# A fused pre-norm graph-attention layer on eight cores: token t·128+p becomes p·8+t in every load, four value tiles and the late query blocks move between the first units

### What is the reference?

```python
h = relu(layernorm(x))                               # x: (8, 1024, 384) fp32
q, k, v = (split_heads(h @ W + b) for W, b in ...)   # 12 heads of 32
scores = q @ k^T / sqrt(32) + beta * adj             # adj: (8, 1024, 1024)
scores = where(adj > 0, scores, -9e15)
out = x + merge_heads(softmax(scores) @ v)
```

### What was edited?

Tile t of every tensor that is laid out by tokens now holds the tokens p·8+t, so that a partition's tokens lie side by side in memory; the contraction index of the weights goes as p·3+c in the same way. x comes in three loads instead of six, Wk and Wq in one each instead of two. The keys of the masks are put in the same order by strided views. The low parts of wk go from VectorE (two of three) to GpSimd. Eighteen of the 36 issues that stack K go from SyncE to GpSimd. Four value tiles instead of five are projected ahead of the first scores; the other four and the three Q1 blocks come one behind each of units 2 to 8, and the turns of the probabilities go one unit at a time up to unit 11. ScalarE writes a Q1 block out whole (`stage_full`), and GpSimd splits it.

```diff
-WARM_AFTER = (0, 7)
-X_TILES = ((0, 1), (1, 2), (2, 3), (3, TPH), (TPH, 6), (6, NT))
+WARM_AFTER = 2
+X_TILES = ((0, 2), (2, TPH), (TPH, NT))
-LATE_V = 2
+LATE_V = 4
+FIRST_LATE = NT - LATE_V
-    x_t = x.rearrange("(t p) d -> p t d", p=P)
+    x_t, out_t, adj_t_rows = (a.rearrange("(p t) d -> p t d", t=NT) for a in (x, out, adj))
...
+        def by_key(a):
+            return a[:].rearrange("p (k t) -> p t k", t=NT)
+        def by_tile(a):
+            return a[:].rearrange("p (t k) -> p t k", t=NT)
+        def v_bank(t):
+            return ps_t[2][:, 0, 0:D] if t % 2 and t < FIRST_LATE else ps_o[:, 0, 0:D]
...
@@ sync
+            def load_w(i, src, ld):
+                sp.dma_start(w_raw[i][:], src.rearrange("(p c) n -> p c n", c=KC)).then_inc(ld, DMA)
+            load_x(0)
+            load_x(1)
+            load_w(0, Wk, wk_ld)
+            load_w(1, Wq, wq_ld)
...
+            load_x(2)
+            load_w(2, Wv, wv_ld)
...
-            for c in range(KC):
+            for c in range(KC - 1):
                 sp.wait_ge(kq_lo, BLOCK_ORDER.index((K1, c)) + 1)
-                for j in range(GH):
-                    stack_k(c, j)
+                for j in range(GH if c else GH // 2):
+                    stack_k(sp, c, j)
@@ gpsimd
+            pool.wait_ge(xn_done, TPH)
+            for c in range(KC):
+                pool.wait_ge(wk_hi, piece(c) + 1)
+                cols = slice(P * c, P * (c + 1))
+                nc.gpsimd.tensor_tensor(wk[:, 1, :, cols].bitcast(f32r), w_raw[0][:, :, cols], wk[:, 0, :, cols],
+                                        ALU.subtract).then_inc(wk_lo, 1)
             invert_std(2)
...
+            for j in range(GH):
+                stack_q0(pool, 0, j)
+            pool.wait_ge(kq_lo, BLOCK_ORDER.index((K1, 0)) + 1)
+            for j in range(GH // 2, GH):
+                stack_k(pool, 0, j)
+            pool.wait_ge(kq_lo, BLOCK_ORDER.index((Q0, 1)) + 1)
+            pool.wait_ge(wv_lo, 1)
+            for j in range(GH):
+                stack_q0(pool, 1, j)
+            pool.wait_ge(kq_lo, BLOCK_ORDER.index((K1, KC - 1)) + 1)
+            for j in range(GH):
+                stack_k(pool, KC - 1, j)
...
             def finish_late():
-                for t in range(NT - LATE_V, NT):
-                    pool.wait_ge(v_copied, t - (NT - LATE_V) + 1)
+                for i in range(LATE_V):
+                    t = FIRST_LATE + i
+                    pool.wait_ge(v_copied, i + 1)
                     nc.gpsimd.tensor_tensor(v[:, t, :], v[:, t, :], b_v[:], ALU.add).then_inc(v_biased, 1)
+                    if i >= 1:
+                        s, c = BLOCK_ORDER[EARLY_BLOCKS + i - 1]
+                        high, low = stage(s, c, 0), stage(s, c, 1)
+                        pool.wait_ge(late_full, i)
+                        nc.gpsimd.tensor_copy(high.bitcast(f32r), low).then_inc(late_hi, 1)
+                        pool.wait_ge(late_hi, i)
+                        nc.gpsimd.tensor_tensor(low.bitcast(f32r), low, high, ALU.subtract).then_inc(late_lo, 1)
...
-                nc.gpsimd.tensor_scalar(m[:], adj_t[:], 0.0, MASKED, ALU.is_le, ALU.mult).then_inc(m_part, 1)
+                nc.gpsimd.tensor_scalar(by_tile(m), by_key(adj_t), 0.0, MASKED, ALU.is_le, ALU.mult).then_inc(m_part, 1)
...
-                nc.gpsimd.tensor_tensor(m[:], m[:], adj_t[:], ALU.add).then_inc(m_done, 1)
+                nc.gpsimd.tensor_tensor(by_tile(m), by_tile(m), by_key(adj_t), ALU.add).then_inc(m_done, 1)
@@ scalar
+            def stage_full(m):
+                s, c = BLOCK_ORDER[m]
+                act.wait_ge(kq_mm, m + 1)
+                for j in range(GH):
+                    act.wait_ge(st_q0[c][j], STACKED)
+                nc.scalar.activation(stage(s, c, 1), kq_bank(m), ACT.Identity,
+                                     bias=nbq[:, c:c + 1]).then_inc(late_full, 1)
...
@@ vector
-                if i == 0:
-                    normalise(0)
-                    normalise(1)
-            split_h(0)
-            split_h(1)
-            normalise(2)
-            normalise(3)
-            split_wk(0)
-            split_h(2)
-            split_h(3)
+            for t in range(TPH):
+                normalise(t)
+            for t in range(TPH):
+                split_h(t)
...
+            masked_max(0)
+            masked_max(1)
+            for u in range(2, FILLED_UNITS):
+                masked_max(u)
+                move(u - 2)
...
@@ tensor
-                                               xb[:, t, P * c:P * (c + 1)], ident[:])
+                                               xb[:, t, :].rearrange("p (n c) -> p c n", c=KC)[:, c], ident[:])
...
+            scores(0)
+            scores(1)
+            project_v(FIRST_LATE)
+            scores(2)
+            for u in range(FILLED_UNITS - 3):
+                turn(u, 0)
+                turn(u, 1)
+                scores(u + 3)
+                if u % 2 and u // 2 < KC:
+                    project_late(u // 2)
+                elif u % 2 == 0 and u // 2 + 1 < LATE_V:
+                    project_v(FIRST_LATE + u // 2 + 1)
```

More of the change, by code:

```diff
@@ L53 @@
 WEIGH_FROM = 3
+FILLED_UNITS = ROUND * WEIGH_FROM
 T_BANKS = 3
@@ L116, in turn @@
             order.append((u, half))
-    for q in range(ROUNDS):
+    for u in range(FILLED_UNITS - 3):
+        turn(u, 0)
+        turn(u, 1)
+    for q in range(WEIGH_FROM, ROUNDS):
         u = ROUND * q
@@ L191, in gnn_layer_kernel @@
             wk = sb("wk", [P, 2, KC, D], early)
+            hT0 = sb("hT0", [P, 2, KC, TPH, P], early)
             k_stage = [sb("k_stage0", [P, 2, N], early)]
[L193 to L196, removed]
+            sb("unused", [P, 2 * D], early)
+            k_stage += [sb(f"k_stage{c}", [P, 2, N], early) for c in range(1, KC)]
             hT1 = sb("hT1", [P, 2, KC, TPH, P], early)
             wq = sb("wq", [P, 2, KC, D], early)
-            k_stage += [sb("k_stage2", [P, 2, N], early)]
+            wv = sb("wv", [P, 2, KC, D], early)
         q_stage = xb[:].rearrange("p t d -> p (t d)").rearrange("p (c s n) -> p c s n", s=2, c=KC)
@@ L231, in gnn_layer_kernel @@
         x_ld = [sem(f"x_ld{i}") for i in range(len(X_TILES))]
-        wk_ld, wq_ld = ([sem(f"{n}_ld{i}") for i in range(len(W_PIECES))] for n in ("wk", "wq"))
-        wv_ld = sem("wv_ld")
+        wk_ld, wq_ld, wv_ld = (sem(f"{n}_ld") for n in ("wk", "wq", "wv"))
         b_ld, bv_ld, beta_ld = sem("b_ld"), sem("bv_ld"), sem("beta_ld")
@@ L244, in gnn_layer_kernel @@
         h_hi, h_lo = sem("h_hi"), sem("h_lo")
-        wk_hi, wk_lo, wk_last_lo = sem("wk_hi"), sem("wk_lo"), sem("wk_last_lo")
+        wk_hi, wk_lo = sem("wk_hi"), sem("wk_lo")
         wq_hi, wq_lo = sem("wq_hi"), sem("wq_lo")
@@ L249, in gnn_layer_kernel @@
         kq_hi, kq_lo = sem("kq_hi"), sem("kq_lo")
+        late_full, late_hi, late_lo = sem("late_full"), sem("late_hi"), sem("late_lo")
         st_k = [[sem(f"st_k{c}{j}") for j in range(GH)] for c in range(KC)]
@@ L282, in stack_q0, with stack_k @@
                                 stage(Q0, c, b)[HD * j:HD * (j + 1)]).then_inc(st_q0[c][j], DMA)
+        def stack_k(queue, c, j):
+            for g, (a, _) in enumerate(TERMS):
+                queue.dma_start(ks[HD * g:HD * (g + 1), GH * c + j, :],
+                                k_stage[c][HD * j:HD * (j + 1), a]).then_inc(st_k[c][j], DMA)
         @block.sync
@@ L288, in load_x @@
                 sp.dma_start(xb[:, tiles, :], x_t[:, tiles, :]).then_inc(x_ld[i], DMA)
[L290 to L297, removed]
+            def load_w(i, src, ld):
[4 more added lines that the diff above has]
+            load_w(1, Wq, wq_ld)
             for i, src in enumerate((bk, bq)):
                 sp.dma_start(b_rows[KC * i:KC * (i + 1), :], src.rearrange("(c p) -> c p", p=P)).then_inc(b_ld, DMA)
[L300 to L304, removed]
+            load_x(2)
+            load_w(2, Wv, wv_ld)
             sp.dma_start(nbeta[:], beta.rearrange("(o n) -> o n", o=1).to_broadcast([P, 1])).then_inc(beta_ld, DMA)
             for t in range(DVE_MASKS):
-                sp.dma_start(adj_early[t][:], adj[P * t:P * (t + 1), :]).then_inc(adj_early_ld, DMA)
+                sp.dma_start(adj_early[t][:], adj_t_rows[:, t, :]).then_inc(adj_early_ld, DMA)
             sp.dma_start(b_v[:], bv.rearrange("(o n) -> o n", o=1).to_broadcast([P, D])).then_inc(bv_ld, DMA)
[L310 to L313, removed]
-            for c in range(KC):
+            for c in range(KC - 1):
                 sp.wait_ge(kq_lo, BLOCK_ORDER.index((K1, c)) + 1)
-                for j in range(GH):
-                    stack_k(c, j)
+                for j in range(GH if c else GH // 2):
+                    stack_k(sp, c, j)
             sp.wait_ge(kq_lo, BLOCK_ORDER.index((Q0, KC - 1)) + 1)
@@ L328, in rows @@
             def rows(a, pair):
-                return a[PAIR * P * pair:PAIR * P * (pair + 1), :].rearrange("(s p) d -> p s d", p=P)
+                return a[:, PAIR * pair:PAIR * (pair + 1), :]
```

(174 more changed lines are left out.)

11 lines of the change are left out of this document (1 added, 10 removed).

### What did one profiled run look like?

How to read it: one execution, slowest core, us unless ns; L and a number is a source line. 1 busy time by engine, 2 the same in 40 slices (tenths; PEclk the granted TensorE clock), 3 DMA queues, 4 the chain that set the end, 5 groups by cost and what they waited for, 6 DMA issues and landing times.

```text
span 240.9 us, 5516 instructions; the slowest of 8 cores (238.6 to 240.9 us)
## 1 busy us (share of the span) xinstructions
PE 232.6 (97%) x2068; PEld 184.1 (76%) x2068; DVE 209.3 (87%) x382; ACT 179.9 (75%) x329; POOL 83.7 (35%) x72
## 2 busy tenths in 40 slices
PE   7989998989999999999999999999999999999995
PEld 7867898978767777787778877788776877778773
DVE  2878973659999999999999999999999999999952
ACT  2356320467988898888988899888988889888861
POOL 1113699959400015959300097761010010100101
PEclk9999999999999999999999999999999999999999
DMA  5994499996600000030436531004000000120001
GB/s 127 255 311 156 101 250 252 218 248 168 157 32 0 3 0 4 1 90 0 151 106 136 143 83 59 34 0 131 3 0 5 0 3 0 65 69 0 3 4 65
DMA packets 11478, 20.67 MB, mean 86 GB/s; under 512 B 1974, under 2 KB 7356, under 8 KB 11452
## 3 DMA queue, kind: packets, MB, share of 16 engines
q1 hardware_dynamic: 9820, 15.61, 24.4%
q0 software_dynamic: 1632, 4.72, 6.8%
HBM read 9.31 MB, written 1.57 MB: 45 GB/s over the span
## 4 chain that ended last, share of the span: by engine, by line
PE 91%; DMA 4%; SPq 2%; issue 1%; DVE 1%; ACT 0%; DVEq 0%
PE ps_t L868 36%; PE ps_s L846 20%; PE ps_o L885 17%; PE ps_s L797 6%; DMA w_raw<-in_L_gnn_Wk 4%; PE ps_o L826 3%; PE ps_t L826 3%; PE ps_o L797 3%; PE ps_s L897 2%; PE ps_t L910 1%; SPq L288 1%; PE ps_t L764 0%; SPq L292 0%; ACT wk L434 0%; SPq L299 0%
## 5 line engine op out<-in xcount | busy, mean ns | idle before, releaser
L488 ACT ACTIVATE prob<-prob,nmax 128x1024 f32<-128x1024 f32 x96 | 110.5, 1153 | 14.8 <-DVE nmax L664 14.8
L664 DVE CUSTOM_DVE_ANT_0 prob<-ps_s,mask 128x1024 f32<-128x1024 f32 x96 | 115.1, 1218 | 0.7
L868 PEld LDWEIGHTS ps_t<-ident,prob 128*128 128x128 f32 x768 | 88.0, 140 | 19.3 <-ACT prob L488 8.2
L868 PE MATMUL ps_t<-ident,prob 128*128 128x128 f32 x768 | 100.6, 274 | 0.0
L678 DVE COPY pT<-ps_t 128x512 f32<-128x512 f32 x96 | 63.9, 685 | 9.9 <-PE ps_t L868 9.9
L846 PE MATMUL ps_s<-ks,qs 96*128 96x512 f32 x192 | 68.7, 439 | 2.6 <-DVE nmax L664 2.0
L500 ACT COPY pT<-ps_t 128x512 f32<-128x512 f32 x96 | 53.5, 581 | 18.1 <-PE ps_t L868 18.1
L399 POOL TENSOR_TENSOR x_res<-o_sb,x_res 128x256 f32<-128x256 f32 x11 | 8.1, 738 | 110.0 <-DVE o_sb L693 110.0
L885 PE MATMUL ps_o<-pT,v 128*32 128x256 f32 x704 | 42.5, 382 | 0.0
L885 PEld LDWEIGHTS ps_o<-pT,v 128*32 128x32 f32 x704 | 20.6, 109 | 19.2 <-DVE pT L678 4.0
L846 PEld LDWEIGHTS ps_s<-ks,qs 96*128 96x128 f32 x192 | 29.0, 190 | 5.4 <-DVE nmax L664 4.4
(11 more groups left out here) (69 smaller groups left out, 154.8 us busy)
## 6 DMA issues: line engine op xcount, KB each, us to landing
ks<-k_stage SPq DMA_DIRECT2D x36, 128.0 KB, 4.3
adj_t<-in_adj POOLq DMA_DIRECT2D x6, 512.0 KB, 4.4
qs<-xb SPq DMA_DIRECT2D x12, 192.0 KB, 3.1
qs<-xb POOLq DMA_DIRECT2D x24, 64.0 KB, 4.1
x_res<-in_x SPq DMA_DIRECT2D x4, 384.0 KB, 3.3
out<-x_res SPq DMA_DIRECT2D x3, 384.0 KB, 2.4
mask<-in_adj SPq DMA_DIRECT2D x2, 512.0 KB, 9.9
xb<-in_x SPq DMA_DIRECT2D x4, 192.0 KB, 4.0
```

Source lines behind the costliest of these rows:

```text
L488: nc.scalar.activation(p[:], p[:], ACT.Exp, bias=nmax[pair % 2][:, s, h:h + 1], scale=-1.0, accum_out=rsum[pair % 2][:, s, h:h + 1]).then_ ...
L664: nc.vector.tensor_tensor_reduce(out=prob[u % P_SLOTS][:], in0=ps_s[:, b:b + 2, :], in1=mask[t % (2 * PAIR)][:].rearrange("p (a n) -> p a ...
L868: last = nc.tensor.transpose(ps_t[T_BANK[u, half]][:, 0, P * k:P * (k + 1)], prob[u % P_SLOTS][:, cols], ident[:])
```

### How fast was the old version?

| what | value |
|---|---|
| time, median of 3 runs | 241.58 us (240.97 to 242.42) |
| profiled execution: its own time | 242.77 us |
| profiled execution: span of the slowest core | 240.9 us |
| PE (TensorE matmul) busy | 232.6 us, 97% |
| DVE (VectorE) busy | 209.3 us, 87% |
| ACT (ScalarE) busy | 179.9 us, 75% |
| POOL (GpSimd) busy | 83.7 us, 35% |
| granted TensorE clock | full in all 40 slices |
| chain that ended last | PE 91%, DMA 4% |

### What was predicted before the run?

The prediction took TensorE to bound the kernel, busy 232.6 of 240.9 us, so only its idle time could be won: 241.6 - 1.0 (Wk wait) - 1.3 (units) = 239.3 us, range 236.9 to 242.2.

### Faster or slower?

New time over old: 1.012, so slower.

| | before | after |
|---|---|---|
| time, median | 241.55 us | 244.76 us |
| ratio after to before, 95% interval | | 1.012 (1.0067 to 1.0172) |
| profiled execution: its own time | 242.77 us | 244.01 us |
| slowest core, span | 240.9 us | 241.7 us |
| span, median of the eight cores | 239.2 us | 240.1 us |

The change makes the kernel slower by 1.2%, about 2.9 us. The median of 244.76 us includes one disturbed execution of 261.13 us; the other three took 244.01, 244.22 and 245.31 us, and the ratio is theirs.

The account below looks back on a forecast made before the run.

Parts of the forecast that it names:

- the price of the strided views on GpSimd: Mask making on GpSimd: a mask took 10.0 us; only the slower case let the strided one take half as long again.
- the first blocks should start about when they did: Kernel start: two tiles' statistics go ahead of the first normalisation, but two transposes leave the stream behind it; no loss counted.
- The wait for the second piece of Wk: At 16.75 us TensorE waits for a late load; one load ahead of x's second half should save 1.0 us.
- The units: From 40 to 70 us, seven projection pieces behind units fill half of TensorE's 2.54 us idle time, saving 1.3 us.
- The rival named: GpSimd's strided mask takes half longer, last late value 5 us late, TensorE waits at first weighing: 243.0 us; slower, chance 0.19.
- The forecast of 64 us: GpSimd's late values and query splits end near 64 us, about when the first weighing needs the values.
- the terms given for it: GpSimd: 18 more issues 9.2 us, some 5 given back by an earlier start; mask 10.0; late values and splits 13 us.

### Why was the prediction wrong?

**The main cause.** A forecast of 239.3 us met 1.2% more than before. Two holes on TensorE account for it, each shown by closing it alone; the larger comes from VectorE's masks. With VectorE's two early masks made through contiguous views, which leaves out the order of their keys, the changed kernel took 241.9 instead of about 244.4 us (the kernel before times the ratio of 1.012); with six more warm products at its start, matmuls of no use that keep TensorE busy until the first tiles are normalised, it took 242.7 us; with both it took 240.8 us, 0.24% under the kernel before. So the masks cost 1.9 to 2.5 us and the start 1.1 to 1.7 us, according to which is mended first. Together that is 3.7 us, more than the 2.9 us that were lost; the rest of the change won 0.75 us. The 244.4 us rest on three executions, and the ratio's interval is 1.3 us to either side.

The span of the median core, which varies less, gives the same order with one price each: 238.7 us before, 240.2 in the changed kernel, 238.3 with contiguous masks, 239.6 with more warm products, 237.7 with both. There the masks cost 1.9 us and the start 0.6 us, in either order, and the rest of the change won 1.0 us. What the start costs beyond that is spread between the cores: the slowest lay 2.0 us above the median core in the changed kernel, 0.6 with the hole filled and 0.8 in the kernel before. Even with both mended, one core's mean clock was 0.993 in two of the executions, and these took 241.8 and 242.4 us.

**The masks: the engine was misread.** The prediction looked for the price of the strided views on GpSimd, let work on VectorE count only where it makes TensorE wait, and had no term for VectorE's two strided masks. There is such a wait. VectorE makes its two masks in between the last K and Q blocks, and in the same line stand the low parts of these blocks and the moves of the first value tiles. Its operations grew from 0.69 and 1.28 us to 1.16 and 2.2 us, some 2.8 us for both masks. In the kernel before, VectorE had emptied the bank 0.73 us before TensorE needed it for the third value tile; in the changed kernel TensorE waited 1.5 us there on all eight cores. The same views put into the kernel before, on VectorE alone, made the same wait of 1.5 us and cost 0.95 us of time.

The Trainium skill, in "SBUF — State Buffer", section "Door 1: The DMA port swizzle", has the rule that would have warned: an access that steps to a new 16-byte line each time pays a penalty, so that four fp32 is as far as one may stride for free. The views step by eight. This case's trace agrees in direction, with factors of 1.7 on both VectorE operations.

**The start: "the first blocks should start about when they did" failed.** The prediction set two transposes that leave TensorE's stream against the later normalisation, and did not ask what TensorE would do in the meantime. Normalising tiles 0 and 1 only behind the statistics of tiles 2 and 3, and loading x two tiles at a time, put the first transposes at 8.2 to 9.7 us instead of 6.6 to 7.3, while the warm-up still ended at 6.0 to 7.1. Six of eight cores then ran at half clock, five until 12.1 to 12.6 us and the slowest until 15.0. Filling the hole with useless products brought back the full clock and 1.7 us. The lateness itself matters less: two cores with a hole of 1.68 and 1.95 us kept the full clock and began their second block at 13.1 and 13.7 us, within the 12.5 to 13.7 of the kernel before, and with the hole filled the first transposes are hardly earlier (8.1 to 9.2 us).

The Trainium skill, in "TensorE: Matmul & The Clock Gate", section "What's actually happening", says that the throttled level is the default and that activity releases it. The trace agrees: the level fell behind the idle stretch and came back under work.

**The wait for the second piece of Wk: right in itself, and not a gain.** The forecast counted 1.0 us for it, and it went. But in the kernel before it was a wait of the slowest core, 1.00 us, and of one more, 0.35 us, not of all eight; and the first block now needs the whole of Wk. With the order of x put back and that load left single, the first product waited 0.9 to 2.0 us for it on seven of eight cores, and two of these lost the clock again. The term of 1.0 us should have been set against the bytes that the first block is made to wait for.

**The units: right, and under-sized.** 1.3 us were counted for the seven projections between the units, half of an idle time of 2.54 us. Of these, 0.64 us were a wait ahead of the first scores that no maximum ended; the other seven cores idled 2.0 to 2.2 us from 40 to 70 us. In the changed kernel it is 0.2 to 0.3 us on every core. From the first value tile to the first weighing the cores took 37.0 to 37.9 us before, and 35.4 to 35.5 us in the changed kernel with contiguous masks: 1.6 to 2.5 us won.

**The rival named: right operation, wrong engine.** The prediction's way to a slower kernel was a strided mask on GpSimd that takes half as long again and a last late value 5 us behind its need. GpSimd's strided mask operation did grow by a third, from 3.64 to 4.79 us, and its whole mask by a fifth, from 8.9 to 10.6 us in three operations; but the last late value was ready 7 us ahead of the first weighing. The forecast of 64 us for it met 64.2, partly by luck: the terms given for it add up to 65.7 (38.5 + 4.2 + 10.0 + 13), and GpSimd came to its mask 6.1 us later instead of 4.2, spent 11.9 us on it instead of 10.0, and needed 7.8 us from there to the last late value instead of 13.

**What stays open.** With both holes closed the unbroken run of 36 matmuls in the stream of blocks still starts at 21.8 us on the median core against 21.1 before, and the chain there begins with the load of the second half of x, which in one piece behind all of Wk and Wq lands at about 14 us; a split of that load was not tried, nor Wk in two loads again. No run closes both holes with the keys in order: of the changed kernels that do all of the work, the fastest took 242.7 us, still 0.46% above the kernel before. The time of an execution exceeded the longest span by 1.9 us in the one profile before, by 2.3 us after, and by 2.1 to 2.4 us in the experiments; that difference is not explained.

### What carries over to other kernels?

A layout that makes loads contiguous moves its strides to whoever reads the data next; price those operations, and look at what stands behind each of them in the same engine's order. When loads are merged or statistics are put ahead, compare the end of the warm-up with the start of the first real matmul, on all cores: here holes of 1.8 to 3.3 us cost six cores of eight the full clock behind them. And read a wait on the slowest core against the other cores before counting it as a gain.

### What did the hardware show that was not expected?

A step of eight fp32 (32 bytes) in the views made VectorE's two operations slower by factors of 1.68 and 1.73 (688 to 1158 ns and 1284 to 2228 ns for 128x1024), and GpSimd's by 1.31 (3.64 to 4.79 us). A step of three fp32 in TensorE's transposes did next to nothing: three transposes took 0.49 us before and 0.50 to 0.51 us after at full clock. And the length of the hole alone did not decide on the clock: ahead of the first transposes one core kept it through 1.95 us and another lost it after 1.80 us, so the same program lost it on six cores of eight.
